# Both heads of a round turned by one DMA transpose in the first attention of a four-part network kernel

### What is the reference?

```python
q, k, v = (proj(wq), proj(wk), proj(wv))                    # 16 heads of 64
scores = jnp.einsum('bhqd,bhkd->bhqk', q, k) * scale
scores = jnp.where(causal, scores, -jnp.inf)
probs = jax.nn.softmax(scores, axis=-1)
out = jnp.einsum('bhqk,bhkd->bhqd', probs, v)
x = _layernorm(x + jnp.einsum('bse,he->bsh', out, wo))
```

### What was edited?

One transpose a round takes both heads' slots. The slots of `hl_job` and `pT_job` are ordered by round first and head second, so that the two slots of a round lie side by side, 9216 bytes a partition. The six semaphores become three, one a round slot. SP waits for the last low part of head 1 (which POOL makes after that of head 0), and for both heads' products of three rounds before. PE, ACT and DVE wait for the common semaphore.

```diff
-        turned = [sem(f"turned{slot}") for slot in range(6)]
+        turned = [sem(f"turned{slot}") for slot in range(3)]
...
         def hl_of(n, e):
-            return hl_job[:, 3 * e + n % 3, :]
-        def turned_of(n, e):
-            return turned[3 * e + n % 3]
+            return hl_job[:, 2 * (n % 3) + e, :]
...
                 elif step[0] == "hi":
                     _, n = step
-                    for e in range(2):
-                        sp.wait_ge(lo_pool, count_of(n, LITTLE, e))
-                        if n >= 3:
-                            sp.wait_ge(av_done, 2 * (n - 3) + e + 1)
-                        sp.dma_start(pT_job[:, 3 * e + n % 3, :, :], hl_of(n, e), transpose=True).then_inc(turned_of(n, e), 16)
+                    sp.wait_ge(lo_pool, count_of(n, LITTLE, 1))
+                    if n >= 3:
+                        sp.wait_ge(av_done, 2 * (n - 3) + 2)
+                    slots = slice(2 * (n % 3), 2 * (n % 3) + 2)
+                    sp.dma_start(pT_job[:, slots, :, :].rearrange("p e k q -> p (e k) q"),
+                                 hl_job[:, slots, :].rearrange("p e k -> p (e k)"), transpose=True).then_inc(turned[n % 3], 16)
...
-                pe.wait_ge(turned_of(n, e), 16 * (n // 3 + 1))      # values(n, e), before the av products
+                pe.wait_ge(turned[n % 3], 16 * (n // 3 + 1))
...
-                                act.wait_ge(turned_of(n, e), 16 * (n // 3))     # before hl_job is written, BIG
+                                act.wait_ge(turned[n % 3], 16 * (n // 3))
...
-                            dve.wait_ge(turned_of(n, e), 16 * (n // 3))         # before hl_job is written, LITTLE
+                            dve.wait_ge(turned[n % 3], 16 * (n // 3))
```

More of the change, by code:

```diff
@@ L862, in values @@
                         k = columns_of(n, size).start // P + j
-                        last = weighted(av_ps[n % 2][:, at:at + D + 1], pT_job[:, 3 * e + n % 3, k, :],
-                                        pT_job[:, 3 * e + n % 3, 9 + k, :], v_all[:, h, j, :], j == 0, j == m)
+                        last = weighted(av_ps[n % 2][:, at:at + D + 1], pT_job[:, 2 * (n % 3) + e, k, :],
+                                        pT_job[:, 2 * (n % 3) + e, 9 + k, :], v_all[:, h, j, :], j == 0, j == m)
                 last.then_inc(av_done, 1)
```

### What did one profiled run look like?

One profiled execution on the slowest core, in us unless ns is written; L12 is line 12 of the kernel. 1 busy time (PEld: TensorE's weight loads), 2 busy tenths in 40 slices (PEclk: granted clock), 3 DMA queues, 4 the chain that ended last, 5 costly groups with the idle time before them and its releaser, 6 DMA issues.

```text
span 419.5 us, 10413 instructions; the slowest of 8 cores (410.8 to 419.7 us)
## 1 busy us (share of the span) xinstructions
PE 330.8 (79%) x3825; PEld 268.2 (64%) x3825; DVE 295.6 (70%) x775; ACT 291.1 (69%) x428; POOL 232.6 (55%) x202
## 2 busy tenths in 40 slices
PE   2767889888888989898769972376699999878693
PEld 1544667666666767677569961254477777778583
DVE  1477798988798888989836667845668888554632
ACT  2369799898999999999832145237858888843532
POOL 3008489797978998999960122004647777940000
PEclk9989699999999999999969885567778888878699
DMA  5524599999999999999999110264459998890000
GB/s 154 93 63 98 129 189 207 198 188 222 177 211 205 199 195 227 241 227 232 192 214 218 48 52 0 68 208 59 93 127 134 178 157 164 142 164 0 2 0 13
DMA packets 215409, 59.62 MB, mean 142 GB/s; under 512 B 204736, under 2 KB 213824, under 8 KB 215360
## 3 DMA queue, kind: packets, MB, share of 16 engines
q1 hardware_dynamic: 215360, 58.96, 75.3%
HBM read 8.49 MB, written 0.13 MB: 21 GB/s over the span
## 4 chain that ended last, share of the span: by engine, by line
PE 49%; DVE 16%; ACT 15%; issue 7%; DMA 6%; POOL 5%; SPq 0%; DVEq 0%; POOLq 0%; ACTq 0%
PE big L833 6%; PE small L672 4%; DMA pT_job<-hl_job 4%; ACT p_job L1032 4%; PE big L886 4%; POOL hl_job L630 4%; PE small L763 3%; PE small L673 3%; PE small L674 3%; PE av L840 3%; PE av L841 3%; PE av L842 3%; ACT hl_job L1030 2%; PE small L833 2%; PE big L678 2%
## 5 line engine op out<-in xcount | busy, mean ns | idle before, releaser
L630 POOL TENSOR_TENSOR hl_job<-p_job,hl_job 128x128 f16<-128x128 f32 (+7 forms) x128 | 160.2, 1290 | 31.7 <-DVE hl_job L1310 18.0
L1032 ACT ACTIVATE p_job<-p_job,neg_max 128x128 f32<-128x128 f32 (+7 forms) x128 | 92.1, 763 | 0.8 <-DVE neg_max L1165 0.8
L645 POOL TENSOR_TENSOR hl_two<-probs,hl_two 128x1024 f16<-128x1024 f32 (+1 forms) x32 | 52.7, 1651 | 39.0 <-ACT probs L1042 37.5
L1165 DVE CUSTOM_DVE_ANT_0 p_job<-big,mask 128x1024 f32<-128x1024 f32 (+3 forms) x64 | 64.7, 1019 | 8.8 <-PE big L833 6.8
L1030 ACT ACTIVATE hl_job<-p_job,neg_max 128x1024 f16<-128x1024 f32 (+3 forms) x64 | 62.9, 983 | 8.2 <-DVE neg_max L1165 5.5
L840 PE MATMUL av<-v_all,pT_job 128*128 128x65 f16 x576 | 60.8, 195 | 8.6 <-DMA pT_job<-hl_job 8.6
L840 PEld LDWEIGHTS av<-v_all,pT_job 128*128 128x128 f16 x576 | 53.3, 98 | 21.6 <-issue 19.3
L841 PE MATMUL av<-v_all,pT_job 128*128 128x64 f16 x576 | 60.5, 196 | 0.0
L842 PE MATMUL av<-v_all,pT_job 128*128 128x65 f16 x576 | 60.3, 194 | 0.0
L842 PEld LDWEIGHTS av<-v_all,pT_job 128*128 128x128 f16 x576 | 54.1, 100 | 0.0
L841 PEld LDWEIGHTS av<-v_all,pT_job 128*128 128x128 f16 x576 | 53.9, 98 | 0.1
(11 more groups left out here) (340 smaller groups left out, 897.5 us busy)
## 6 DMA issues: line engine op xcount, KB each, us to landing
h_nat<-in_L_ffn_h_w SPq DMA_DIRECT2D x2, 1024.0 KB, 9.3
pT_job<-hl_job SPq DMA_TRANSPOSE x64, 4.7
w_qk<-in_L_attn_Wqkv_w SPq DMA_DIRECT2D x2, 512.0 KB, 5.9
w_nat<-in_L_ffn_w_w SPq DMA_DIRECT2D x3, 256.0 KB, 3.0
x_tok<-in_x SPq DMA_DIRECT2D x2, 256.0 KB, 4.5
w_qk<-in_L_attn_wq SPq DMA_DIRECT2D x8, 64.0 KB, 3.1
w_qk<-in_L_attn_wk SPq DMA_DIRECT2D x8, 64.0 KB, 3.8
w_vo<-in_L_attn_wv SPq DMA_DIRECT2D x1, 512.0 KB, 7.2
```

What stands on the lines that cost most here:

```text
L630: nc.gpsimd.tensor_tensor(hl_of(n, e)[:, WIDTH + columns.start:WIDTH + columns.stop], p_of(n, e)[:, columns], hl_of(n, e)[:, columns], ALU ...
L645: nc.gpsimd.tensor_tensor(part_of(n, size, e, 1), probs_of(n, size, e), part_of(n, size, e, 0), ALU.subtract).then_inc(pl_done, 1)
L1032: nc.scalar.activation(place, place, ACT.Exp, scale=-1.0, bias=bias).then_inc(exp_done, 1)
L1165: nc.vector.tensor_tensor_reduce(out=p_of(n, e)[:, columns], in0=(big, small)[size][e][:, 0:keys], in1=mask[:, S - keys:S], scale=-SCALE, ...
```

### How long did it take before?

| | us |
|---|---|
| time before, median of 3 runs | 418.06 (415.91 to 420.41) |
| the profiled execution, its own time | 421.85 |
| its span, slowest core | 419.7 |
| spans of the 8 cores | 410.8 to 419.7 |
| busy in the span: PE / DVE / ACT / POOL | 330.1 / 295.6 / 291.7 / 232.7 |
| one subtraction of POOL (L630), mean over all sizes | 1.286 |
| transposes of `pT_job` in the chain that ended last | 7% of the span |

### What happened to the run time?

Run time went up by 1.0%.

The changed kernel takes 421.98 us (median of 12 runs, 420.89 to 426.0) beside 418.85 us of the kernel before (12 runs): a ratio of 1.0103, interval 1.0073 to 1.0134, that is 4.3 us slower. A second comparison, beside other executions of the kernel before, gave 1.0122 (1.005 to 1.0194). The ratios leave out executions in which a die ran at a lower granted clock, which the two medians do not, so the 4.3 us is the ratio's and not the medians' difference of 3.1 us; where I average over the cores of a profile, I take those with a granted clock above 0.9 and call them undisturbed.

What follows compares the result with a forecast made beforehand. With no engine idle for long in the first attention, the transposes' start and landing decide: five chain pieces, 1 us each after POOL's backlog takes part back, add 5 us to 418, giving 423 us, range 415.5 to 431.

Steps and rivals of the forecast that it cites:

- head 0's later landing would reach the end through the chain of waits: First attention: five chain transposes of 5.3 to 6.3 us each grow 0.7 to 2.9 us, the chain 3.5 to 14.5 us.
- head 0 would be at hand some 2.9 us later: Each round: large transpose starts 0.4 to 1.2 us later, lands 6 to 7 us after that; before, head 0 took 4.6.
- head 1 would land 0.7 us later: Each round: head 1 landed some 6.9 us after head 0's start before; with the joint transpose some 0.7 us later.
- the saved issue is worth nothing because SP limits nothing: SP, each round: one transpose issue is saved, one issue taking 2.4 us, on an engine said to limit nothing.
- the strongest counter-argument of the prediction: Chain transposes queue; one large may lose less than two small; 1 us less a piece gives 413 us; faster by over 1%: 0.14.
- the lag of three rounds would hide it in all but the later rounds: First attention: the lag hides most of the later landing; three of the chain's five transposes lie in the last rounds.
- the five transposes in the chain that ended last would each grow, by 1 us when POOL's backlog is counted: First attention: each grows 0.7 to 2.9 us; POOL's backlog takes part back, leaving 1 us a piece, 5 us in all.
- the projection behind the attention would stay as it is: The projection after the attention is PE's and stays unchanged.

### Why was the prediction right in its sum, and wrong in some of its steps?

The main cause of the 4.3 us (ratio 1.0103, interval 1.0073 to 1.0134): one transpose has one landing, so PE can't begin head 0's products before head 1's tiles have landed too. With two transposes as before, but PE made to wait for both, the kernel took 1.0086 (1.0034 to 1.0138) of the time before. With only the transposes' start held until head 1 was ready it took 1.0011 (0.996 to 1.0061). The whole has three parts, told here by how much longer the middle core of a die ran (the median of its four cores' spans, over the dies whose cores all kept a granted clock above 0.9). Joined waits with two transposes cost 3.3 to 3.5 us. The later start on top of them brought this to 7.4 and 7.5 us in two kernels, though alone it cost 0.9. One large transpose in place of the two small ones left 5.2.

- **That head 0's later landing would reach the end through the chain of waits: right.** The prediction was 423 us, 5 us more than the 418 of the kernel before, and 4.3 us were measured. The direction rests on this mechanism; that the size came out so close is in part luck, as the points below show. PE's waits for landings went from 8.6 to 14.7 us a core to 17.4 to 20.1, and the transposes in the chain that ended last from 4 to 9% of the span to 11 to 17%.
- **That head 0 would be at hand some 2.9 us later: right in kind, too large.** (The middles of the prediction's own terms, a start 0.8 us later and a landing 6.5 us after it, give 2.7 us, and 0.4 us for head 1.) Counted from POOL's last subtraction of the round, head 0 landed after 5.35 us before and 7.21 us after: 1.9 us later.
- **That head 1 would land 0.7 us later: wrong, and in its sign.** It landed after 8.10 us before and 7.21 us after: 0.9 us earlier. The prediction added up one pair of issues that nothing delays. In fact SP was behind: before the change it began head 0's transpose on average 1.0 us after POOL had its last part, in the last eight rounds 1.7 us; 0.9 us of the 1.0 passed while it was still issuing an earlier one; a pair took 5.4 us from the first start to the second end. The single transpose began 0.1 us after head 1's last part and was issued in 4.7 us.
- **That the saved issue is worth nothing because SP limits nothing: wrong.** Between 134 and 149 us of the profile before, SP issues transposes with no pause between them. With all the waits of the change but two small transposes a round, the kernel took 1.0241 (1.014 to 1.0341) of the time before, or 1.020 by the two of its four executions in which all cores kept their granted clock, and in the same comparison the changed kernel 1.0122 (1.005 to 1.0194). The intervals overlap, but two kernels of that kind, with the slots in the old and in the new places, had middle cores 7.4 and 7.5 us longer than the kernel before, and the changed one 5.2. So the strongest counter-argument of the prediction (less time lost between the parts of one large transpose) is likely real; it gave back about a third of what joining and delaying two small ones would have cost, and not all.
- **That the lag of three rounds would hide it in all but the later rounds: true for most of the loss, not for the waits.** Up to 145 us PE waited 1.3 us for landings before and 5.3 us after; from 145 to 240 us 10.4 and 13.3 us (means of the undisturbed cores). The first 15 rounds (between POOL's last subtractions) took 94.3 us before and 95.7 and 95.1 us in two profiles after, the last 16 took 88.2 us and 90.0 and 91.6. So more than half of the new waits came early, where they cost about 1 us, and more of the loss lies late, as predicted. The cores of one profile differ among themselves by as much (the first 15 rounds took 92.9 to 97.9 us before), so the split is rough.
- **That the five transposes in the chain that ended last would each grow, by 1 us when POOL's backlog is counted: too simple.** There are eight of 7.5 to 8.9 us after, where five of 5.3 to 6.3 us had been (slowest cores; over all cores three to six before and six to nine after). Their sum grew by some 35 us (from 29 to 64), the kernel by 4.3: what the chain passes through and what it costs are two things, presumably because other ways of nearly the same length lay beside it, which no run here shows. The 1 us a piece, and so the 5 us, was a guess that came out well.
- **That the projection behind the attention would stay as it is: right.** From the last product of the first attention to the end of the kernel an undisturbed core took 177.5 us before and 177.4 us after.

One effect I had not foreseen at all: the costs don't add. The later start alone cost nothing that could be measured (1.0011) and joining all waits 1.0062, but both together, still with two transposes, 1.020 to 1.024; by the middle cores 0.9 and 3.3 us singly, 7.4 and 7.5 us together. Why, is a reading of the traces that no run isolates. Alone, the later start falls into the time in which SP is behind anyway; with joined landings its 0.7 us a round lies on PE's path. Joined waits slow the loop, so SP's backlog goes (head 0's start from 1.0 to 0.3 us after its last part), and the delay that the backlog had hidden shows.

On completion, the Trainium skill's page "DMA: Bandwidth & Descriptors", section "Why a DMA increments its semaphore by 16 and not by 1", says that only the full count of 16 means that all data has landed. The traces agree with what follows from it here: where PE waited for the large transpose, head 0's products started only after its sixteenth mark, which came on average 7.2 us after POOL's last part.

### What carries over to other kernels?

Before joining two transfers, ask who uses the first one's data first: their joint landing is the later of the two, and if that user is on the loop that sets the pace, a lag of some rounds does not save it (here a lag of three rounds hid all but 4.3 us of 32 times 1.9 us). Look also at the issuing engine's own timeline: where it issues without a pause, small transfers queue there, and a larger one has something to give. And a delay that costs nothing alone may cost in full once a second change has used up the slack that hid it, so test the parts together as well as singly.

### What was not expected of the hardware?

- A transpose of 9216 bytes a partition (1.18 MB) was issued in 4.72 us on average, two of 4608 bytes in 5.1 to 5.4 us from the first start to the second end. From its start to its landing the large one took 7.1 us, the pair 7.4 to 7.8. So joining them saves 0.3 to 0.7 us of 7.4 to 7.8.
- 1.18 MB in 4.72 us of issue is 250 GB/s. Where no other transpose was in flight, the packets of a large one ran for 4.43 us from the first to the last (median of eight on the slowest core), which is 266 GB/s. The Trainium skill's page "DMA: Bandwidth & Descriptors", section "Latency and other measured facts", has 261 GB/s for a transpose over a middle dimension that is not contiguous and 350 to 400 GB/s for a contiguous one. Here source and destination are contiguous in each partition, and the trace, with 250 to 266 GB/s, is near the lower figure; the measurement decides.
- The issue of a small transpose varies: 1.75 to 4.2 us on the slowest core, with 2.4 us in the middle. A missing pause does not explain the long ones: of those over 3.4 us, on all cores of the kernel before, 83% started within 0.2 us of the last one's end, of all of them 80%. What makes them long no run here tells.
